# Start addresses of the split products' operands moved in five projection stages

**Profile.** The page is one execution under the profiler, slowest core; times in us unless marked ns, Lnnn a source line. Parts: engine busy times, 40 slices in busy tenths (PEclk is TensorE's granted clock), DMA queues, the critical chain, the costliest instruction groups (busy, mean ns, idle before and its releaser), DMA issues. The chain is left out here.

```text
span 3196.0 us, 93942 instructions
## 1 busy us (share of the span) xinstructions
PE 3068.2 (96%) x36400; PEld 2392.6 (75%) x36400; DVE 1833.1 (57%) x3389; ACT 1499.1 (47%) x3674; POOL 578.8 (18%) x1410
## 2 busy tenths in 40 slices
PE   8999999999999999999997999998999998799999
PEld 6888887767777777777775888777877887688884
DVE  5656668478888888888883444422333333444523
ACT  4555555377777777777772222122333433212210
POOL 0000001045555555555541000000000000300000
PEclk9999999999999999999998999999999999899999
DMA  5333333466666666666665443223333332644301
GB/s 200 99 106 93 111 92 99 155 197 208 209 209 208 206 212 213 210 207 207 209 203 152 119 128 109 55 119 128 99 91 116 99 99 83 195 129 121 92 27 53
DMA packets 503913, 452.87 MB, mean 142 GB/s; under 512 B 33778, under 2 KB 468466, under 8 KB 498547
## 3 DMA queue, kind: packets, MB, share of 16 engines
q1 hardware_dynamic: 471538, 367.06, 37.8%
q0 software_dynamic: 32256, 84.27, 8.2%
HBM read 321.10 MB, written 130.02 MB: 141 GB/s over the span
## 5 line engine op out<-in xcount | busy, mean ns | idle before, releaser
L809 PEld LDWEIGHTS ps_o<-weights_t,v_all 32*128 32x128 f32 x17408 | 509.8, 186 | 106.9 <-issue 98.3
L809 PE MATMUL ps_o<-weights_t,v_all 32*128 32x128 f32 x17408 | 558.7, 276 | 2.3 <-ACT o_t L712 1.8
L793 PE MATMUL ps_scores<-k_slot,q_slot 128*32 128x288 f32 (+1 forms) x8192 | 524.7, 397 | 6.9 <-PEq L96 4.7
L701 ACT ACTIVATE probs<-masked,shift 128x544 f32<-128x544 f32 x512 | 382.8, 748 | 243.6 <-DVE shift L743 241.1
L743 DVE CUSTOM_DVE_ANT_0 masked<-ps_scores,reach,scale_now 128x544 f32<-128x544 f32 x512 | 389.8, 761 | 157.9 <-PE ps_scores L793 157.5
L793 PEld LDWEIGHTS ps_scores<-k_slot,q_slot 128*32 128x32 f32 x8192 | 240.8, 110 | 200.1 <-issue 7.3
L756 DVE STREAM_TRANSPOSE weights_t<-probs 128x544 f32<-128x544 f32 x512 | 377.2, 737 | 22.9 <-ACT probs L706 10.8
L706 ACT ACTIVATE probs<-probs,inv 128x544 f32<-128x544 f32 x512 | 375.8, 734 | 0.0
L949 DVE TENSOR_TENSOR y<-y,s_ps 128x512 f32<-128x512 f32 x256 | 158.8, 682 | 377.8 <-PE s_ps L60 377.8
L908 ACT ACTIVATE s_h_hi<-s_h_raw 128x2048 fp32r<-128x2048 f32 x64 | 122.9, 1920 | 526.4 <-PE s_ps L60 519.2
L84 POOL COPY k_slot<-k_pool 128x256 f32 x1024 | 355.8, 409 | 31.0 <-issue 30.5
(11 more groups left out here) (163 smaller groups left out, 4700.8 us busy)
## 6 DMA issues: line engine op xcount, KB each, us to landing
v_all<-vpool_in SPq DMA_DIRECT2D x1024, 128.0 KB, 2.8
qT_scratch<-turned SPq DMA_DIRECT2D x64, 512.0 KB, 3.2
q_slot<-qT_scratch POOLq DMA_DIRECT2D x64, 512.0 KB, 3.6
oT_scratch<-o_t POOLq DMA_DIRECT2D x128, 256.0 KB, 5.1
s_h_raw<-oT_scratch SPq DMA_DIRECT2D x32, 1024.0 KB, 5.8
aT_scratch<-s_o_t SPq DMA_DIRECT2D x32, 1024.0 KB, 5.7
s_h_raw<-aT_scratch SPq DMA_DIRECT2D x32, 1024.0 KB, 5.8
w_raw<-w_in SPq DMA_DIRECT2D x12, 1024.0 KB, 6.3
```

What stands on the lines that cost most here:

```text
L701: act.activation(probs[:, k % BUF, :], masked[:, k % 2, :], ACT.Exp, bias=shift[:, k % BUF:k % BUF + 1], scale=-1.0, accum_out=total[:, k ...
L793: m = pe.matmul(ps_scores[q * S:(q + 1) * S, k % 2, cols], q_slots[j][:, head, r * S:(r + 1) * S], k_slots[j][:, pages, head * PSIZE:(head ...
L809: m = pe.matmul(ps_o[:, q, 0:GS], v_all[rows, j, t, e * D:(e + 1) * D], weights_t[rows, g, :, t * S:(t + 1) * S], start=t == 0, stop=t == NPP)
```

**Timings so far.**

- time, median of 3 runs: 3212.56 us (3209.01 to 3212.89)
- profiled execution, own time: 3197.57 us
- its span: 3196.0 us
- mean granted clock of TensorE: 0.982
- TensorE matmuls (PE): 3068.2 us, 96% of the span, 36400
- weight loads (PEld): 2392.6 us, 75%, 36400
- VectorE (DVE): 1833.1 us, 57%
- ScalarE (ACT): 1499.1 us, 47%
- GpSimd (POOL): 578.8 us, 18%

**Reference program.**

```python
def _L0_cond_ref(x, ...):                 # 32 query heads, 8 key heads, D = 128
    q = einsum("bsd,ed->bse", x, Wq); k = ...Wk; v = ...Wv      # stage 1
    q, k = rope(rmsnorm(q)), rope(rmsnorm(k))
    k_all, v_all = concat(cache[block_table], own)              # 512 cached keys + 32
    o = softmax(mask(q @ k_all.T * SCALE)) @ v_all              # stage 2
    return einsum("bse,de->bsd", o, Wo)                         # stage 3
def _L0_attn_ref(q, w_qkv, w_dense):
    qkv = q @ w_qkv.T                                           # values of y, stage 4
    attn = softmax(causal(qs @ ks.T * scale)) @ vs              # stage 4
    return attn @ w_dense.T                                     # stage 5
def reference(x, ...):
    x = x + _L0_attn_ref(_L0_cond_ref(x, ...), ...)
    return x + _L0_ffn_ref(_L0_cond2_ref(x, ...), ...)          # stage 6
```

**Change tried.** Each moved operand gets a tile 32 elements (128 bytes) longer for each partition, and starts a given number of fp32 elements into it. In stage 1 the x tiles start 4 elements in (16 bytes), in stage 3 the weights 12 (48 bytes), for the values of y the weights 16 (64 bytes), in stage 4 the weights 2 (8 bytes), in stage 5 the head tiles 32 (128 bytes). Instructions, their order and their shapes stay as they are.

```diff
--- before.py
+++ after.py
@@ -53,6 +53,12 @@
 GS = G * S
 
 
+def shifted(nc, hold, name, rows, cols, first):
+
+    whole = hold(nc.sbuf_tensor(name, [P, rows * cols + 32], F32R))
+    return whole[:, first:first + rows * cols].rearrange("p (r n) -> p r n", n=cols)
+
+
 def split_product(pe, out, a_hi, a_lo, b_hi, b_lo, start, stop):
 
     pe.matmul(out, a_hi, b_hi, start=start, stop=False)
@@ -102,8 +108,8 @@
         tab_q = k_pool[:, quarter:2 * quarter].rearrange("p (k t d) -> p k t d", k=2, d=D)
         tab_k = k_pool[:, 2 * quarter:3 * quarter].rearrange("p (t k d) -> p k t d", k=2, d=D)
         early = k_pool[:, 3 * quarter:4 * quarter]
-        x_hi = hold(nc.sbuf_tensor("x_hi", [P, KC, TOK], F32R))
-        x_lo = hold(nc.sbuf_tensor("x_lo", [P, KC, TOK], F32R))
+        x_hi = shifted(nc, hold, "x_hi", KC, TOK, 4)
+        x_lo = shifted(nc, hold, "x_lo", KC, TOK, 4)
         early_tiles = c["early_tiles"]
         w_raw, turning, by_cos, by_sin, squares = (early_tiles[k] for k in ("w_raw", "turning", "by_cos", "by_sin", "squares"))
         w_hi = [early_tiles["w_hi0"], hold(nc.sbuf_tensor("w_hi1", [P, KC * 512], F32R))]
@@ -829,7 +835,7 @@
                     values(GROUPS - 4 + g, g, LAST, part)
 
 
-def over_heads(nc, name, w_in, heads, result, tokens_first, ready, loads, beside):
+def over_heads(nc, name, w_in, heads, result, tokens_first, ready, loads, beside, w_shift, h_shift):
 
 
 
@@ -840,11 +846,11 @@
     with ExitStack() as opened:
         hold = opened.enter_context
         w_raw = hold(nc.sbuf_tensor(f"{name}_w_raw", [P, 2, G, HID], F32))
-        w_hi = hold(nc.sbuf_tensor(f"{name}_w_hi", [P, 2, G, HID], F32R))
-        w_lo = hold(nc.sbuf_tensor(f"{name}_w_lo", [P, 2, G, HID], F32R))
+        w_hi = shifted(nc, hold, f"{name}_w_hi", 2 * G, HID, w_shift).rearrange("p (k g) n -> p k g n", g=G)
+        w_lo = shifted(nc, hold, f"{name}_w_lo", 2 * G, HID, w_shift).rearrange("p (k g) n -> p k g n", g=G)
         h_raw = hold(nc.sbuf_tensor(f"{name}_h_raw", [P, 2, BS, GS], F32))
-        h_hi = hold(nc.sbuf_tensor(f"{name}_h_hi", [P, 2, G, SPAN], F32R))
-        h_lo = hold(nc.sbuf_tensor(f"{name}_h_lo", [P, 2, G, SPAN], F32R))
+        h_hi = shifted(nc, hold, f"{name}_h_hi", 2 * G, SPAN, h_shift).rearrange("p (k g) n -> p k g n", g=G)
+        h_lo = shifted(nc, hold, f"{name}_h_lo", 2 * G, SPAN, h_shift).rearrange("p (k g) n -> p k g n", g=G)
         ps = hold(nc.psum_tensor(f"{name}_ps", [P, 2, 4, 512], F32))
         w_loaded = [hold(nc.semaphore(f"{name}_w_loaded{k}")) for k in range(2)]
         h_loaded = [hold(nc.semaphore(f"{name}_h_loaded{k}")) for k in range(2)]
@@ -987,8 +993,8 @@
         hold = opened.enter_context
         BANKS = 6
         w_raw = hold(nc.sbuf_tensor("yv_w_raw", [P, KC, HK * D], F32))
-        w_hi = hold(nc.sbuf_tensor("yv_w_hi", [P, KC, HK * D], F32R))
-        w_lo = hold(nc.sbuf_tensor("yv_w_lo", [P, KC, HK * D], F32R))
+        w_hi = shifted(nc, hold, "yv_w_hi", KC, HK * D, 16)
+        w_lo = shifted(nc, hold, "yv_w_lo", KC, HK * D, 16)
         rows = hold(nc.sbuf_tensor("yv_rows", [P, 3, HK * D], F32))
         ps_v = hold(nc.psum_tensor("yv_ps", [P, BANKS, 512], F32))
         w_loaded = [hold(nc.semaphore(f"yv_w_loaded{k}")) for k in range(2)]
@@ -1079,8 +1085,8 @@
     with ExitStack() as opened:
         hold = opened.enter_context
         WC = 5 * D
-        w_hi = hold(nc.sbuf_tensor("s4_w_hi", [P, 2, KC, WC], F32R))
-        w_lo = hold(nc.sbuf_tensor("s4_w_lo", [P, 2, KC, WC], F32R))
+        w_hi = shifted(nc, hold, "s4_w_hi", 2 * KC, WC, 2).rearrange("p (t k) n -> p t k n", k=KC)
+        w_lo = shifted(nc, hold, "s4_w_lo", 2 * KC, WC, 2).rearrange("p (t k) n -> p t k n", k=KC)
         q_t = hold(nc.sbuf_tensor("s4_q_t", [P, 2, BS, G, S], F32))
         k_t = hold(nc.sbuf_tensor("s4_k_t", [P, 2, SPAN], F32))
         v_r = hold(nc.sbuf_tensor("s4_v_r", [P, 2, 4, D], F32))
@@ -1487,7 +1493,7 @@
             over_heads(nc, "s3", a["wo"], scratch["oT"],
                        lambda span, j: y[:, j, span * SPAN:(span + 1) * SPAN], tokens_first=False,
                        ready=(y_cleared, 1), loads=lambda sp: None,
-                       beside=lambda pool: pool.memset(y[:, :, :], 0.0).then_inc(y_cleared, 1))
+                       beside=lambda pool: pool.memset(y[:, :, :], 0.0).then_inc(y_cleared, 1), w_shift=12, h_shift=0)
             values_of_y(nc, a, scratch, y, y_hi, y_lo, (w_raw, w_loaded))
             stage4(nc, c, a, scratch, y_hi, y_lo, w_raw, w_loaded, (x2, x_loaded))
         mix = hold(nc.sbuf_tensor("s6_mix", [P, TILES, S], F32))
@@ -1522,7 +1528,7 @@
             m.then_inc(f["mix_done"], 1)
 
         over_heads(nc, "s5", a["wd"], scratch["aT"], lambda span, j: x2[:, span * 4 + j, :], tokens_first=True,
-                   ready=(x_loaded, 16), loads=loads, beside=mixes)
+                   ready=(x_loaded, 16), loads=loads, beside=mixes, w_shift=0, h_shift=32)
         stage6(nc, c, a, x2, f, out)
```

**Predicted.** TensorE, busy 96% of the span, was taken to bound the kernel. With no work added or removed and each interval within 1 ns of 227 (8 us), the forecast was 3,211 us, range 3,185 to 3,230.

**After the run.** The kernel now needs 0.87% more time.

| | before | after |
|---|---|---|
| time, median of 11 runs each | 3211.85 us (3197.27 to 3223.73) | 3239.97 us (3222.69 to 3267.82) |
| ratio | | 1.0087, 95% interval 1.0055 to 1.0119 |
| span of the profiled execution | 3196.0 us | 3233.3 us |
| TensorE busy | 3068.2 us | 3099.5 us |
| VectorE, ScalarE busy | 1833.1, 1499.1 us | 1833.2, 1499.1 us |

A forecast was written before the change was run, and what follows sets the result against it.

The forecast's parts named there:

- TensorE bounds the kernel, and the change touches only its 7,680 split matmuls: Whole kernel: TensorE busy 96% of the span; the split-product matmuls hold about 1,741 us, only their start addresses move.
- The rounding of moved tiles by ScalarE and VectorE stays hidden: Writing the moved tiles: works ahead of TensorE; even 5% more stays hidden apart from the first tiles of each stage.
- The 13 ns over 512 columns look like a fixed cost per pass, so each distance stays within 1 ns of 227: Split matmuls: 227 ns against 213 ns; excess fixed, not a collision; within 1 ns is 8 us, all gone 102 us.
- The way to the other side that was named: One or two stages: new distance makes load and stream collide, adding 12 us, ending at 3,225 us; chance of slower 0.18.

The follow-up runs named there:

- single pairs: Separate kernel, TensorE alone: one fp32r stationary and one streamed tile, 64 matmuls back to back per pair of start offsets; 226.7 ns between starts at distance 0.

**Why the prediction was wrong.**

The main cause of the outcome, shown: the change takes the operands of the split products off a common step of 256 bytes. The starts of the 512-column fp32r matmuls, each with the next weight load beside it, then no longer settle 226.7 ns apart but mostly 229 to 236 ns, and TensorE, which was busy for 96% of the span, does this 7,680 times. The five stages became 32.3 us longer in the profile; the time rose by 28 us. With the added bytes raised from 128 to 256 and no offsets the kernel took 0.9999 of the time before (0.9975 to 1.0022); with the added 128 bytes and no offsets 1.0105; with the offsets and 256 bytes 1.0103. That the load and the stream hold each other up is the reading that fits: with TensorE alone, moving one of the two costs time, and moving both by 32, 64 or 128 bytes costs none. How they do it was not shown.

- **TensorE bounds the kernel, and the change touches only its 7,680 split matmuls.** Right: VectorE and ScalarE kept their busy times (1833.2 and 1499.1 us), the waits of TensorE stayed within 3 us in each group.
- **The rounding of moved tiles by ScalarE and VectorE stays hidden.** Right, 1833.1 us of VectorE before and 1833.2 us after.
- **The 13 ns over 512 columns look like a fixed cost per pass, so each distance stays within 1 ns of 227.** This is the step that failed. The runs show 226.7 ns in step and 228.9 to 237.7 ns for every other pair of offsets, with nothing beside TensorE, and in the change the 7,680 matmuls start about 4 ns further apart on average. Nothing in the sum had tried another distance than the one before. The step rested on plain fp32 products: 450 ns for 512 columns and 130 ns for 128, both some 23 ns over two cycles a column. Both numbers were misread. They are the busy time of a group divided by its matmuls, and the matmuls come eight at a time. The busy time of eight counts seven distances and one whole passage (592 and 272 ns), which adds (592 - 429) / 8 = 20 ns in one case and (272 - 109) / 8 = 20 ns in the other. That is why the excess looked the same for both. In the trace of the kernel before, the starts themselves are 429 ns and 109 ns apart, 2 to 3 ns over two cycles a column:

```profile
500.80 1.04 PE L549 MATMUL ps_turn<-ident,turning 128*128 128x128 f32 x8
501.59 0.48 PE L58 MATMUL ps_proj<-w_hi,x_hi 128*128 128x512 f32 x1
...
3141.06 3.17 PE L1428 MATMUL s_ps_out<-s_wb,s_y_t 128*128 128x512 f32 x7
```

  The product after the eight of 128 columns starts 0.79 us after the first of them, not 1.04 us. Seven of 512 columns take 3.17 us with the last one's passage of 0.59 us, so (3.17 - 0.59) / 6 = 0.43 us each. The plain fp32 products, which stream at half the columns per second, hardly have the excess at all. In step it is indeed the same for 512 and 256 fp32r columns (226.7 and 120.0 ns, 13.3 ns over one cycle a column each), but that is one pattern among several and says nothing of other offsets.
- **The evidence against a fixed cost was in the trace.** The first matmuls of the values of y run at the lower level of 1.2 GHz (granted clock 0.50), after a pause of TensorE of 12.8 us. Their starts are 0.427 us apart, which is 512 columns and nothing more: in the kernel after, 2106.24 to 2108.80 us are six distances, 0.427 us each. The window and the timeline of the kernel after:

```profile
2105.90:2108.30 2.40, 2.40 (x7) 1.89 (x6) 2.40 (x2) 1.37 (x1) 0.00 (x0) 0.50 0.02 9
```
```profile
2105.25 0.76 PE L64 MATMUL yv_ps<-yv_w_hi,y_hi 128*128 128x512 f32 x1 [12.83 <-DVE yv_w_lo L1054]
2105.81 0.63 PE L65 MATMUL yv_ps<-yv_w_lo,y_hi 128*128 128x512 f32 x1
2106.24 0.63 PE L66 MATMUL yv_ps<-yv_w_hi,y_lo 128*128 128x512 f32 x1
...
2108.80 0.63 PE L66 MATMUL yv_ps<-yv_w_hi,y_lo 128*128 128x512 f32 x1
```

  The kernel before shows the same in the same place: after the first, five distances of 0.427 us (2085.55 to 2087.68 us), then the starts settle at 227 ns.

```profile
2085.55 0.63 PE L59 MATMUL yv_ps<-yv_w_lo,y_hi 128*128 128x512 f32 x1
...
2087.68 0.47 PE L58 MATMUL yv_ps<-yv_w_hi,y_hi 128*128 128x512 f32 x1
```

  At the lower level the excess is gone, at the upper it is there, and so it is no fixed time and no fixed number of cycles. Together with the plain fp32 products this points to reads that do not keep up at the full rate; no run shows the reads themselves. The Trainium skill, "TensorE: Matmul & The Clock Gate", section "Wait — 56ns, not 53.3ns?", gives 426.7 ns and 215.7 ns for 512 columns at the two levels; the first agrees with the 427 ns here, the second does not: no fp32r matmul of 512 columns with a weight load beside it settled below 226.7 ns. A second sign was the start of each group in stage 4: after the small products of the heads the first starts before the change were 240, 235, 233, 236, 224, 231 ns apart, and only after eleven did they settle at 227. A fixed cost has no such settling.
- **The way to the other side that was named: load and stream collide and add 4 ns to 3,072 matmuls, 12 us.** This mechanism is the one that the runs bear out, and its size per matmul was right (2 to 5 ns), but it was given one or two stages and 3,072 matmuls. All five changed, 7,680 matmuls: (4.7 x 2304 + 4.4 x 1536 + 3.7 x 384 + 4.5 x 1920 + 2.2 x 1536) / 1000 = 31 us.
- **What was overlooked in the diff.** The 128 bytes by which each moved tile grew. They put lo out of step with hi in every stage, in stage 3 and stage 5 on both sides, and without any of the start offsets the kernel with them takes 1.0105 times as long as before.

**What to carry to other kernels.**

Where TensorE streams fp32r tiles of 512 columns with a load of 128 weight columns beside each, keep all operands a multiple of 256 bytes apart and their starts on 32 bytes, and check it again after adding anything small to a tile or ahead of it. For other shapes measure first: with 256 columns the step of 256 bytes was the slower choice by 1.4 ns. Read the cost of a pipelined instruction from the distances between starts; a busy time divided by a count takes in the passage of the last one of each group, and in short groups that is most of the excess. A constant excess per instruction is a fixed cost only if something that could change it has been seen to change: look for stretches at the other clock and for starts that still have to settle. When a distance or an alignment is the subject, also list what the edit moves by accident.

**What the runs showed of the hardware.**

- A back-to-back 128x512 fp32r matmul with its weight load takes 226.7 ns at 2.4 GHz, which is 544 cycles, where the operands are a multiple of 256 bytes apart and on 32 bytes, and 228.9 to 237.7 ns at the other offsets tried as single pairs; at 1.2 GHz it takes 427 ns, which is 512 cycles, in the kernel before and after alike.
- The same offsets need not give the same distance. With the stationary tile moved by 16 bytes, a single pair takes 233.3 ns, but in stage 1 of the kernel with the offsets and 256 bytes 29 of 82 stretches settle at 226.7 ns and 52 at 233.3.
- Plain fp32 matmuls start 429 ns apart with 512 columns and 109 ns with 128, 2 to 3 ns over two cycles a column, also with a weight load for each.
- With 256 columns a fp32r matmul takes 120.0 ns in step and 118.6 ns with the streamed tile moved by 16 bytes.
- A start off 32 bytes costs even where both operands move together: 237.7 ns at 4 bytes, 231.1 at 8, 233.3 or 231.1 at 16, 226.7 at 32. The Trainium skill, "SBUF — State Buffer", section "Specifications (TRN2)", gives lines of 16 bytes and asks for two or more hits in a line; a line of 16 bytes by itself would make the start at 16 bytes a clean one, and here it was slow.
- The starts settle into repeating patterns (235, 240, 232 ns in the first stretch of stage 1 after the change; a cycle of nine starts from 226 to 236 ns for the values of y), and the same offsets can have more than one: 48 bytes settled at 233.3 ns once and 230.0 ns once. A pattern that a distance gives is therefore to be measured over more than one start.
- A smaller weight load is no help: with 64 and 32 stationary columns at distance 0 the starts are 230.0 and 231.6 ns apart.
- How the reads are divided inside, so that 256 and 32 bytes come out, was not settled, nor what picks one of several patterns, nor whether other types than fp32r have such steps.
